# Heads even first, then odd: projection, split and ring transfers by output tile in a four-block transformer kernel

### What does this kernel compute?

```python
# block 1: LayerNorm, modulation by c, grouped-query attention, GELU MLP
q = (h @ wq.T).reshape(b, n, HKV, REP, HD)
k = (h @ wk.T).reshape(b, n, HKV, HD)
v = (h @ wv.T).reshape(b, n, HKV, HD)
scores = jnp.einsum('bqgrh,bkgh->bgrqk', q, k) * (1.0 / np.sqrt(HD))
a = jax.nn.softmax(scores, axis=-1)
out = jnp.einsum('bgrqk,bkgh->bqgrh', a, v).reshape(b, n, d)
return out @ wo.T
...
# block 2
qkv = (x @ w_qkv + b_qkv) * gamma_qkv
attn = jnp.einsum('bqhd,bkhd->bhqk', q, k) * scale
attn = jax.nn.softmax(attn, axis=-1)
out = jnp.einsum('bhqk,bkhd->bqhd', attn, v).reshape(b, n, c)
return gamma_attn_out * (out @ w_proj + b_proj)
```

### What was edited?

Slot i of the rings now holds head 2(i mod 8) + i // 8: the even heads first, then the odd ones. With the weights' order by element, the even heads are output tile 0 of q and k, the odd ones tile 1. For chunk 0 of blocks 1 to 3 the projections run tile after tile, in banks of PSUM of their own; rounding, splitting, ring transfers and their semaphores go by tile. The transfers are issued tile 0 of k and q of chunk 0, then k's other tile and chunk 1. Peaks and scores wait for tile 0 and for tile 1 only where its heads come up, or where the turned scores begin. In blocks 1 and 2 the early peaks come before the projection of q of chunk 1, with one filler in block 2 instead of nine. The output projection's weights are now gathered by eight DMAs a block straight into the new order, in place of two DMAs and an addition on GpSimd; the loads of w_o, w_1 and w_2 come in that order as before. In block 1, k has one tile only.

```diff
+HT = H // DT
...
-WARM_PEAKS = {1: 1, 2: 9}
+WARM_PEAKS = {1: 1, 2: 1}
...
-        w_o = sb("w_o", [P, G, D])
+        w_o = sb("w_o", [P, PAIRS, D])
...
-        q_loaded = [sem("q_loaded0"), sem("q_loaded1")]
-        k_loaded = [sem("k_loaded0"), sem("k_loaded1")]
+        q_loaded = [[sem(f"q_loaded{c}{t}") for t in range(DT)] for c in range(2)]
+        k_loaded = [[sem(f"k_loaded{c}{t}") for t in range(DT)] for c in range(2)]
 
 
         def seq(l, c):
 
             return 2 * l + c + 1
+
+        def part(l, c, t):
+
+            return DT * (seq(l, c) - 1) + t + 1
+
+        def parts(l, c):
+            return DT * seq(l, c)
+
+        def head_of(i):
+
+            return DT * (i % HT) + i // HT
...
+        def k_slots(l, t):
+
+            return slice(0, KV) if l == 1 else slice(HT * t, HT * (t + 1))
+
+        def q_slots(t):
+            return slice(HT * t, HT * (t + 1))
...
+        K_HALVES, Q_HALVES = ((TS[0], OB), TS), (PK[0], PK[1])
+
+        def half_bank(l, which, c, t):
+
+            if which == "k":
+                return (K_HALVES[c][t], 0) if l > 1 else (K_BANK[c], NC * t)
+            if c or l == 0:
+                return (OB if l == 2 else Q_BANK[c]), NC * t
+            return ((OB, PK[0])[t] if l == 1 else Q_HALVES[t]), 0
+
+        def half_of(l, which, c, t):
+            b, col = half_bank(l, which, c, t)
+            return ps[:, b, col:col + NC]
+
+        def shares_bank(l, which, c):
+            return half_bank(l, which, c, 1)[1] > 0
...
-            def load_proj(l):
+            def load_proj(l, t):
                 sp.wait_ge(S["proj_done"], seq(l - 1, 1))
-                if l == 1:
-                    sp.wait_ge(S["wo_cleared"], 1)
-                sp.dma_start(w_o[:, 0:PAIRS, :], wo[l - 1][:, 0:G:2, :]).then_inc(S["ld_wo"], 16)
-                sp.dma_start(w_o[HD:P, PAIRS:G, :], wo[l - 1][0:P - HD, 1:G:2, :]).then_inc(S["ld_wo"], 16)
+                for j in range(GH):
+                    h = head_of(HT * t + j)
+                    own = wo[l - 1][Q4 * (h % GH):Q4 * (h % GH) + HD, h // GH:G:2, :].rearrange("e b d -> b e d")
+                    sp.dma_start(w_o[Q4 * j:Q4 * (j + 1), t, :], own).then_inc(S["ld_wo"], 16)
...
-            def load_k(l, c):
-                heads = KV if l == 1 else H
-                for r, part, ready in ((0, 0, "k_rounded"), (2, 0, "k_rounded"), (1, 1, "k_split")):
+            def load_k(l, c, t):
+                for r, low, ready in ((0, 0, "k_rounded"), (2, 0, "k_rounded"), (1, 1, "k_split")):
                     if r == 2 and c and l in (1, LAST):
                         continue
-                    sp.wait_ge(S[ready], seq(l, c))
-                    sp.dma_start(ring_rows(k_ring, r)[:, 0:heads, toks(c)].bitcast(F32), k_parts(l, part, c)).then_inc(k_loaded[c], 16)
-
-            def load_q(l, c, rows):
-                for r, part, ready in ((0, 0, "q_rounded"), (1, 0, "q_rounded"), (2, 1, "q_split")):
+                    sp.wait_ge(S[ready], parts(l, c) if l == 1 else part(l, c, t))
+                    sp.dma_start(ring_rows(k_ring, r)[:, k_slots(l, t), toks(c)].bitcast(F32), k_half(l, low, c, t)).then_inc(k_loaded[c][t], 16)
+
+            def load_q(l, c, t, rows):
+                for r, low, ready in ((0, 0, "q_rounded"), (1, 0, "q_rounded"), (2, 1, "q_split")):
                     if r not in rows:
                         continue
-                    sp.wait_ge(S[ready], seq(l, c))
-                    sp.dma_start(ring_rows(q_ring, r)[:, c, :, :].bitcast(F32), q_parts(part, c)).then_inc(q_loaded[c], 16)
+                    sp.wait_ge(S[ready], part(l, c, t))
+                    sp.dma_start(ring_rows(q_ring, r)[:, c, q_slots(t), :].bitcast(F32), q_half(low, c, t)).then_inc(q_loaded[c][t], 16)
...
-                load_k(l, 0)
-                load_q(l, 0, (0, 2) if l == 1 else (0, 1, 2))
-                load_k(l, 1)
+                load_k(l, 0, 0)
+                load_q(l, 0, 0, (0, 2) if l == 1 else (0, 1, 2))
+                if l > 1:
+                    load_k(l, 0, 1)
+                load_k(l, 1, 0)
+                if l > 1:
+                    load_k(l, 1, 1)
+                load_q(l, 0, 1, (0, 1, 2))
                 if l < LAST:
-                    load_q(l, 1, (0, 1))
-                loads = [lambda: load_proj(l), lambda: load_w1(l), lambda: load_w2(l)]
+                    for t in range(DT):
+                        load_q(l, 1, t, (0, 1))
+                loads = [lambda: load_proj(l, 0), lambda: load_proj(l, 1), lambda: load_w1(l), lambda: load_w2(l)]
...
-                pool.wait_ge(S["ld_wo"], 16 * 2 * l + 16)
-                for p in range(PAIRS):
-                    last = TT(w_o[:, p, :], w_o[:, p, :], w_o[:, PAIRS + p, :], ALU.add)
-                last.then_inc(S["wo_joined"], 1)
-                if l == LAST:
-                    return
-                pool.wait_ge(S["wo_joined"], l)
+                pool.wait_ge(S["ld_wo"], 16 + 128 * l)
                 for p in range(PAIRS):
                     last = TT(w_o[:, p, :], w_o[:, p, :], gates[:, 2 * (l - 1), :], ALU.mult)
                 last.then_inc(S["wo_scaled"], 1)
...
-            def project_part(bank, at, c, done, parts=DT, fresh=None):
-
+            def project_part(l, c, which, at, done, tiles=DT, fresh=False):
+
+                def product(i, t, w, a, **ends):
+                    b, col = half_bank(l, which, c, i)
+                    return mm(ps[:, b, col:col + NC], w[:, t, at + P * i:at + P * (i + 1)], a[:, c, t, :], skip_group_check=True, **ends)
+
+                def opens(i, t, n):
+                    return t == 0 and n == 0 and half_bank(l, which, c, i)[1] == 0
+
+                if l and not c:
+
+                    for i in range(tiles):
+                        for t in range(DT):
+                            if fresh and not i:
+                                wait_rounded(l, 0, c, t)
+                            for n, w in enumerate((wqkv_hi, wqkv_lo)):
+                                product(i, t, w, h_hi, start=opens(i, t, n), stop=False)
+                        if fresh and not i:
+                            pe.wait_ge(S["h_ready"], norm(l, 0, c))
+                        for t in range(DT):
+                            last = product(i, t, wqkv_hi, h_lo, start=False, stop=(t == DT - 1))
+                        last.then_inc(S[done], DT // tiles)
+                    return
                 for t in range(DT):
                     if fresh:
-                        wait_rounded(*fresh, t)
+                        wait_rounded(l, 0, c, t)
                     for n, w in enumerate((wqkv_hi, wqkv_lo)):
-                        for i in range(parts):
-                            mm(ps[:, bank, NC * i:NC * (i + 1)], w[:, t, at + P * i:at + P * (i + 1)], h_hi[:, c, t, :],
-                               start=(t == 0 and n == 0 and i == 0), stop=False, skip_group_check=True)
+                        for i in range(tiles):
+                            product(i, t, w, h_hi, start=opens(i, t, n), stop=False)
                 if fresh:
-                    pe.wait_ge(S["h_ready"], norm(*fresh))
-                for t in range(DT):
-                    for i in range(parts):
-                        last = mm(ps[:, bank, NC * i:NC * (i + 1)], wqkv_hi[:, t, at + P * i:at + P * (i + 1)], h_lo[:, c, t, :],
-                                  start=False, stop=(t == DT - 1), skip_group_check=True)
-                last.then_inc(S[done], 1)
+                    pe.wait_ge(S["h_ready"], norm(l, 0, c))
+                for i in range(tiles):
+                    for t in range(DT):
+                        last = product(i, t, wqkv_hi, h_lo, start=False, stop=(t == DT - 1))
+                    last.then_inc(S[done], DT // tiles)
 
             def project_k(l, c):
                 if c == 0:
                     pe.wait_ge(S["wqkv_split"], 1 if l == 0 else l + DT + 1)
-                project_part(K_BANK[c], D, c, "k_summed", 1 if l == 1 else DT, (l, 0, c))
+                project_part(l, c, "k", D, "k_summed", 1 if l == 1 else DT, True)
...
+            def wait_half(l, half):
+
+                if l > 1:
+                    pe.wait_ge(k_loaded[half][1], 48 * (l - 1))
+                if half == 0:
+                    pe.wait_ge(q_loaded[0][1], 48 * l)
...
+                    if m == HALF // 2:
+                        wait_half(l, half)
...
-                    pe.wait_ge(S["q_split"], seq(l, 1))
+                    pe.wait_ge(S["q_split"], parts(l, 1))
                     pe.wait_ge(S["ones_loaded"], 16)
+                    for half in range(2):
+                        wait_half(l, half)
...
-                pe.wait_ge(k_loaded[1], 48 * l)
+                pe.wait_ge(k_loaded[1][0], 48 * l)
...
+                if u == GU + LAG3T:
+                    for half in range(2):
+                        wait_half(LAST, half)
...
-                keep_warm(PK[0], WARM_KEYS)
```

(156 more changed lines are left out.)

64 lines of the change are left out of this document (26 added, 38 removed).

### Where does the old version spend its time?

How to read it: one execution, slowest core, us unless ns; L and a number is a source line. 1 busy time by engine, 2 the same in 40 slices (tenths; PEclk the granted TensorE clock), 3 DMA queues, 4 the chain that set the end, 5 groups by cost and what they waited for, 6 DMA issues and landing times. The chain is left out here.

```text
span 381.4 us, 7401 instructions; the slowest of 8 cores (378.1 to 381.4 us)
## 1 busy us (share of the span) xinstructions
PE 353.2 (93%) x2762; PEld 286.8 (75%) x2762; DVE 259.5 (68%) x615; ACT 212.7 (56%) x444; POOL 162.1 (43%) x250
## 2 busy tenths in 40 slices
PE   8989899898999999999997999999999998999986
PEld 7578678898877766688996767766699986565776
DVE  4652675857998875378459997975376638999542
ACT  4544443621775668745561665758746328989162
POOL 4499464100268007644010286008461247995020
PEclk9999999999999999999998999999999996999999
DMA  7999359934362100000094442000000295000000
GB/s 192 283 289 318 121 115 213 211 80 116 84 222 83 58 2 0 2 2 1 2 219 95 144 149 83 3 2 2 2 7 0 62 251 208 2 3 0 2 3 27
DMA packets 15320, 34.88 MB, mean 91 GB/s; under 512 B 1850, under 2 KB 11547, under 8 KB 13228
## 3 DMA queue, kind: packets, MB, share of 16 engines
q1 hardware_dynamic: 14660, 33.82, 32.3%
q10 hardware_dynamic: 624, 0.59, 0.7%
HBM read 26.60 MB, written 0.28 MB: 70 GB/s over the span
## 5 line engine op out<-in xcount | busy, mean ns | idle before, releaser
L1273 ACT ACTIVATE probsT<-ps 128x512 f32<-128x512 f32 x128 | 73.7, 599 | 36.6 <-PE ps L909 33.1
L547 POOL TENSOR_TENSOR rstd<-veps,neg_half 128x2 f32<-128x2 f32 x15 | 10.5, 703 | 125.2 <-DVE veps L1514 115.2
L909 PE MATMUL ps<-q_ring,k_ring 128*128 128x256 f32 x256 | 55.0, 298 | 2.1 <-ACT probsT L1273 1.8
L909 PEld LDWEIGHTS ps<-q_ring,k_ring 128*128 128x128 f32 x256 | 42.0, 190 | 13.1 <-ACT probsT L1273 7.3
L1652 DVE TENSOR_REDUCE neg_max<-ps 128x1 f32<-128x512 f32 x64 | 41.5, 684 | 9.8 <-PE ps L859 9.4
L577 POOL TENSOR_TENSOR w_lo<-w,w_hi 128x256 fp32r<-128x256 f32 x64 | 47.2, 768 | 0.0
L1642 DVE TENSOR_REDUCE neg_part<-ps 128x2 f32<-128x512 f32 x64 | 39.9, 683 | 6.8 <-PE ps L851 6.8
L1333 ACT ACTIVATE hid_hi<-ps,vec 128x256 fp32r<-128x256 f32 x56 | 26.6, 474 | 31.7 <-PE ps L1086 31.4
L1782 DVE TENSOR_TENSOR hid_lo<-ps,hid_hi 128x256 fp32r<-128x256 f32 x56 | 23.1, 420 | 22.9 <-ACT ps L1334 22.9
L922 PE MATMUL ps<-probsT,v_aug 128*32 128x256 f32 x512 | 34.3, 385 | 0.0
L1086 PE MATMUL ps<-h_hi,w_hi 128*128 128x256 f32 x112 | 31.6, 305 | 1.6 <-DVE hid_lo L1782 1.5
(11 more groups left out here) (170 smaller groups left out, 835.4 us busy)
## 6 DMA issues: line engine op xcount, KB each, us to landing
w<-in_w SPq DMA_DIRECT2D x8, 1024.0 KB, 6.9
ada_rest<-in_ada_w SPq DMA_DIRECT2D x1, 3584.0 KB, 31.0
q_ring<-stage SPq DMA_DIRECT2D x14, 256.0 KB, 4.5
k_ring<-stage SPq DMA_DIRECT2D x11, 256.0 KB, 4.1
q_ring<-zeros_ones SPq DMA_DIRECT2D x5, 512.0 KB, 9.6
k_ring<-zeros_ones SPq DMA_DIRECT2D x5, 512.0 KB, 19.8
w_qkv<-in_wqkv SPq DMA_DIRECT2D x3, 768.0 KB, 4.7
rows<-in_rows SPq DMA_DIRECT2D x1, 1152.0 KB, 16.0
```

The lines of the kernel that those rows point to most:

```text
L909: last = mm(ps[:, TS[u % 2], NC * j:NC * (j + 1)], k_ring[:, k_head(l, i), P * kt:P * (kt + 1)], q_ring[:, c, i, :], start=True, stop=True)
L1273: A(probsT[:, prob_tile(u), :], ps[:, TS[u % 2], :], ACT.Exp).then_inc(S["exp_done"], 1)
```

### How long did it take before?

| | before |
|---|---|
| timed runs, median (3 runs) | 386.21 us (382.9 to 386.49) |
| profiled execution | 383.2 us |
| its span, slowest core | 381.4 us (all cores 378.1 to 381.4) |
| PE busy | 353.2 us (93%) |
| DVE busy | 259.5 us (68%) |
| ACT busy | 212.7 us (56%) |
| POOL busy | 162.1 us (43%) |
| granted TensorE clock, slowest core | 0.986 of full speed |

### Faster or slower?

The kernel now needs 1.0% more time.

| | before | after |
|---|---|---|
| timed runs, median | 385.61 us (4 runs, 382.9 to 386.49) | 389.03 us (4 runs, 387.84 to 390.18) |
| ratio, after to before | | 1.010, 95% interval 1.005 to 1.015 |
| profiled execution; its span | 383.2; 381.4 us | 389.89; 388.1 us |
| spans of the eight cores | 378.1 to 381.4 us | 376.2 to 388.1 us |

The change made the kernel 1% slower. But the fastest core went from 378.1 to 376.2 us while the slowest went from 381.4 to 388.1: core by core, four gained 0.4 to 4.6 us, two lost 1.6 and 2.9, and two lost 6.7 and 7.1.

What follows compares the result with a forecast made beforehand. TensorE was 93% busy, so the gain was at most idle or filler time at three attention starts: -0.5 - 1.5 - 0.6 + 0.6 = -2.0 us, 0.3 more from the clock, 386.2 - 2.3 = 383.9 us, between 380.5 and 387.3.

Steps and rivals of the forecast that it cites:

- Block 1's start: Start of block 1's attention: with half of q wanted first, 0.5 us of the 0.71 us idle before the first peaks returns.
- Block 2's start: Start of block 2's attention: half operands ahead and chunk 1's projections filling the wait win 1.33 us idle and more: 1.5 us.
- Block 3's start: Before block 3's scores: filler unchanged, only 0.86 us of idle time to win, say 0.6 us.
- The clock: At block 2's start: 0.3 us more gained from the clock being held up.
- Block 3's distance tiles: Block 3: w_1 5 us later against 3.6 us slack; VectorE loses up to 1.4 us, taken as 0.6 us.
- the change leaves its work alone: Steady part of attention and the MLPs: TensorE's work is left alone by the change; no term in the sum.
- The prediction's way to the other side: GpSimd a full 5 us behind in block 3, shift transfers queued 0.5 us per block in blocks 1 and 2: near 389 us.

### Why was the prediction wrong?

The prediction was 383.9 us, 380.5 to 387.3; measured were 389.03 against 385.61 us, 1% slower. The main cause is on GpSimd's side, in two places. In block 3, SyncE issues the MLP's first weights (w_1) behind eight DMAs of the output projection's weights (w_o) instead of two; GpSimd comes late to a distance tile that it makes behind w_1's casts, and VectorE waits for it, 3.80 us on the slowest core. In block 1, a VectorE operation with two SBUF inputs is shut out while GpSimd's streams over w_1 and w_2 run: 8.36 and 8.29 us on two of eight cores, for an operation that takes 0.29 us alone.

With GpSimd held away from those operations and nothing else changed, the kernel took 383.5 us, as long as before the change (ratio 0.998, 0.995 to 1.001); with w_1 also ahead of w_o in block 3 it took 379.8 us (ratio 0.984, 0.979 to 0.989). By these runs the stall costs about 5.5 us of the slowest core's time and late w_1 in block 3 about 3.7. The split depends on which is mended first: w_1 ahead of w_o in block 3 alone took 380.1 us, 8.9 us less than the changed kernel, in four executions of which one had the higher time of 388.0. The change with both mended wins 4 to 6 us (379.8 against 384.1 us beside it; 6 by the ratio).

Step by step:

- Block 1's start, predicted -0.5 us: the idle time before the first peaks went (0.71 us to none) and they came 0.7 us sooner, but the first turned score came only 0.2 us sooner. The time between was not counted.
- Block 2's start, predicted -1.5 us: it was -2.7 us from the last hidden matmul of block 1 to the first turned score (15.2 + 10.7 to 11.2 + 12.0). The first peaks came 4.0 us sooner, as the projections of q and v of chunk 1 went behind them and nine fillers (2.17 us) became one (0.38 us); 1.3 us of this were given back before the turned scores. The term was sized by the visible idle time of 1.33 us and left out that the fillers were time to be won as well.
- Block 3's start, predicted -0.6 us: -0.9.
- The clock, predicted -0.3 us: the median core's granted clock went from 0.991 to 0.995 of full speed, but no run shows what this was worth at block 2's start.
- Block 3's distance tiles, predicted +0.6 us and 1.4 at most. This step had the right mechanism and the wrong size. It put w_1 5 us later against a slack of 3.6 us. Counted from the last hidden matmul of block 2, w_1 was issued 6.1 us later on the slowest core, and the first score came 1.0 us sooner; against that score w_1's first cast was 7.4 us later, and VectorE waited 3.8 us. The scores took 37.5 us instead of 35.1 in the median and up to 41.0. A gain at the start of a stage shortens the slacks behind it, so a slack between two engines has to be taken anew when the change moves one end of it forward.
- The step that failed outright: that in the steady part of attention "the change leaves its work alone". TensorE's work is the same there, but not what it waits for: on two cores of the profile block 1's turned scores lasted 65.6 and 66.4 us instead of 57.7, as TensorE waited 7.21 us for the VectorE operation of 8.36 us. The sum had no term for this; by the run with the hold it is the larger share.
- The time is that of the slowest of eight cores. In the profile two had the stall and six had not. A loss that hits one or two cores in eight sets the result nearly as surely as one that hits all, and adding medians of gains cannot show it.

The prediction's way to the other side (near 389 us, GpSimd behind in block 3 and shift transfers queued behind added issues) named the place of a part of the loss; that its number is nearly the measured one is luck, as it has no stall in it and the shifts are not what cost the time. Shifts did queue behind w_o DMAs, but only when all eight were put behind one group's shift: TensorE then waited 1.3 to 2.2 us for it in block 1, whose scores took 59.7 us instead of 57.6, and the kernel took 392.97 us.

That the stall is a meeting of the two engines over SBUF inputs, and not VectorE's own, rests on two runs. With the reciprocals' operation reading one tensor, it took 0.285 to 0.289 us inside the same stream, and the next operation with two SBUF inputs was shut out instead, for 6.3 to 7.5 us, on eight of eight cores (398.1 us). With GpSimd's streams laid between such operations, none was long. The Trainium skill, in "SBUF — State Buffer", section "Who interferes with whom", states that a VectorE instruction with two SBUF inputs contends with a GpSimd instruction that reads SBUF, and that `tensor_reduce` never does on trn2. These traces agree on both: with two inputs the reciprocals' operation took up to 0.93 us inside GpSimd's streams even where it was not shut out, and as a `tensor_reduce` never more than 0.289. The same page of the Trainium skill, section "SBUF: two separate sides", states that whichever starts first has the shared ports "for the whole instruction". Here the wait reached over some 12 GpSimd instructions, 0.69 us apart, so the measurement goes beyond one instruction.

What stays open: why the stall came with the change, and what decides whether the two-input operation slips into a gap or is shut out.

- The change moved GpSimd's streams one shift group later, but they met the reciprocals' operations and the additions before it as well: 45 times in the profile of the kernel before, the longest 0.92 us, against 41 times after, two above 8 us. The old kernel with w_1 one group later took 386.4 us (ratio 1.000) with 40 meetings in its profile and none above 0.93 us. The changed kernel with w_1 back in its old place in every block still had one of 3.73 us. So no run shows that the loads' order in blocks 1 and 2 brought the stall.
- The moment of the start does not decide alone. On one core the operation began 0.50 us into a GpSimd instruction and took 0.38 us; on two others it began 0.04 and 0.12 us into one and took over 8 us; but a case 0.06 us into one in the kernel before took 0.82 us.
- The kernel with w_1 first in block 3 and no hold took 380.1 us without a stall in its profile, although its block 1 is the same code as in the changed kernel; how often the stall falls cannot be told from four executions each.
- In five of 46 executions of the kernel before, made beside the experiments, single cores stood at 386.1 to 386.8 us. No trace of them was kept. If these are stalls too, the hold mends something that is older than the change.

### What carries over to other kernels?

Splitting a load into several DMAs also delays all that its queue issues behind it: list those loads, and work out for each consumer the new slack against the new, earlier times. Look for VectorE operations with two SBUF inputs that run beside long streams on GpSimd, above all where one tensor is read twice only for convenience, and place the stream between them by a semaphore rather than hope for a gap. When single cores fall back, compare their timelines with a fast core's at the same event before anything else.

### What did the runs show that was not expected?

- An operation of 0.29 us on VectorE took 8.36 us beside two streams of GpSimd back to back, on two of eight cores at once (8.29 us on the other) and not on the six that are left.
- Taking the shared input away from one operation made the kernel slower (398.1 us against 389.0), because the wait moved to the next such operation and became regular.
- Eight DMAs of w_o took SyncE 5.27 us to issue, 0.66 us each, where two had taken 1.9 us in block 3.
- Ring transfers of 128 KB landed in 2.4 to 2.5 us in the median, where those of 256 KB had taken 4.1 to 4.5.
